# ScalarE's second LayerNorm of a block, issued one turn later behind the transposed-output copies

## The diff under test

`norm2(b)` is the same ScalarE instruction with the same waits. It stood at the end of turn b+1; it now stands in turn b+2, after the copies of `g0` and `g1` and before the third evacuation of a projection. On SyncE, the store of the sum of block i-2 takes the place in the middle of turn i at which x of block i-1 was reloaded to `XS`, and the reload goes to the end of the turn, where the store was. The last block's LayerNorm and store follow the loop.

```diff
@@ attn_sync
+        def store_x1(b):
+            s.wait_ge(p_x1, b + 1)
+            s.dma_start(out=dx1[b * 128 + 1:(b + 1) * 128 + 1, :],
+                        in_=XS[:]).then_inc(d_st, 16)
...
             if has(i + 3):
                 load_x(i + 3)
-            if has(i - 1):
-                if i - 1 >= 1:
-                    s.wait_ge(d_st, 16 * (i - 1))
-                s.dma_start(out=XS[:], in_=din["x"][(i - 1) * 128:i * 128, :]
-                            ).then_inc(d_xs, 16)
+            if has(i - 2):
+                store_x1(i - 2)
...
             if has(i - 1):
-                s.wait_ge(p_x1, i)
-                s.dma_start(out=dx1[(i - 1) * 128 + 1:i * 128 + 1, :],
-                            in_=XS[:]).then_inc(d_st, 16)
+                if i - 1 >= 1:
+                    s.wait_ge(d_st, 16 * (i - 1))
+                s.dma_start(out=XS[:], in_=din["x"][(i - 1) * 128:i * 128, :]
+                            ).then_inc(d_xs, 16)
+        store_x1(NB - 1)
@@ attn_scalar
+        def norm2(b):
+            q = 20 * (b % 2)
+            s.wait_ge(p_l2, b + 1)
+            if b >= 1:
+                s.wait_ge(p_x1, b)
+            s.activation(LN2[:], PS[:, 2560:3584], AF.Identity,
+                         bias=SA2[:, q + 16:q + 17],
+                         scale=SA2[:, q + 15:q + 16]).then_inc(a_ln2, 1)
...
             if wb:
                 tev("g1", i - 1, OGT[:, 1024:2048])
+            if has(i - 2):
+                norm2(i - 2)
             if pj:
                 evac(i + 1, 2)
...
-            if wb:
-                b = i - 1
-                q = 20 * (b % 2)
-                s.wait_ge(p_l2, b + 1)
-                if b >= 1:
-                    s.wait_ge(p_x1, b)
-                s.activation(LN2[:], PS[:, 2560:3584], AF.Identity,
-                             bias=SA2[:, q + 16:q + 17],
-                             scale=SA2[:, q + 15:q + 16]).then_inc(a_ln2, 1)
+        norm2(NB - 1)
```

## The program it belongs to

```python
# per sequence: x is [4096, 1024]; 16 heads, key size 64, value size 128
a = layernorm(x)
q, k, v, g = rope(a @ Wq), rope(a @ Wk), a @ Wv, a @ Wg
o = retention(q, k, v)              # decayed, causal, in chunks, with a state S
o = rms_norm(o) * g_norm_w * silu(g)
x = x + layernorm(o @ Wo)           # the second LayerNorm: this is the sum x1
h = silu(depthwise_conv3(bit_linear(layernorm(x), w1)))
y = x + layernorm(bit_linear(h, w2))
# bit_linear: activations rounded to 8 bits, weights to -1, 0, 1
```

## Baseline

| what | value |
| --- | --- |
| median of 3 runs | 2579.5 us (2570.36 to 2583.18) |
| profiled execution, span of its slowest core | 2574.5 us |
| spans of the 8 cores | 2557.3 to 2574.5 us |
| PE busy | 2117.6 us, 82% |
| DVE busy | 1674.4 us, 65% |
| ACT busy | 1302.6 us, 51% |
| POOL busy | 457.8 us, 18% |

### One profiled run, no edit

The page is one execution under the profiler, slowest core; times in us unless marked ns, Lnnn a source line. Parts: engine busy times, 40 slices in busy tenths (PEclk is TensorE's granted clock), DMA queues, the critical chain, the costliest instruction groups (busy, mean ns, idle before and its releaser), DMA issues. The chain is left out here.

```text
span 2574.5 us, 38026 instructions; the slowest of 8 cores (2557.3 to 2574.5 us)
## 1 busy us (share of the span) xinstructions
PE 2117.6 (82%) x11906; PEld 1068.4 (41%) x11906; DVE 1674.4 (65%) x2434; ACT 1302.6 (51%) x1888; POOL 457.8 (18%) x593
## 2 busy tenths in 40 slices
PE   0399999988999999989943587888878897979997
PEld 0144454444444444444422333343434443434553
DVE  0165566656656656767744676787868687778774
ACT  0266766555555555555523555554545454545441
POOL 0023233222222222323321001000111110100012
PEclk9799999999999999999975799998989999999998
DMA  9944442442343443443451001112121121111122
GB/s 164 144 129 132 148 142 101 146 144 97 138 154 98 138 144 109 144 144 123 135 202 59 25 25 43 28 40 49 50 50 50 25 58 42 49 41 33 34 50 65
DMA packets 89727, 237.66 MB, mean 92 GB/s; under 512 B 17321, under 2 KB 25769, under 8 KB 89275
## 3 DMA queue, kind: packets, MB, share of 16 engines
q1 hardware_dynamic: 69451, 193.28, 22.4%
q0 software_dynamic: 10864, 33.56, 8.2%
q10 hardware_dynamic: 9216, 8.39, 1.0%
HBM read 210.02 MB, written 41.95 MB: 98 GB/s over the span
## 5 line engine op out<-in xcount | busy, mean ns | idle before, releaser
L366 PE MATMUL PS<-WBIG,XT 128*128 128x512 bf16 x3072 | 756.1, 393 | 3.5 <-DMA WBIG<-wg 2.1
L1038 PE MATMUL PS<-WBIG 128*128 128x512 fp8e4 (+2 forms) x2112 | 506.2, 385 | 55.0 <-DVE WBIG L1189 55.0
L1021 PE MATMUL PS<-XQF,WBIG 128*128 128x512 bf16 (+2 forms) x2304 | 521.1, 375 | 21.0 <-DVE A L1183 20.5
L366 PEld LDWEIGHTS PS<-WBIG,XT 128*128 128x128 bf16 x3072 | 298.4, 101 | 320.5 <-issue 44.6
L1159 DVE SCALAR_TENSOR_TENSOR A<-PS,CW,A 128x510 f32<-128x510 f32 (+2 forms) x288 | 197.8, 687 | 246.2 <-ACT A L1082 245.0
L1038 PEld LDWEIGHTS PS<-WBIG 128*128 128x128 bf16 (+2 forms) x2112 | 226.0, 108 | 296.6 <-issue 85.6
L1021 PEld LDWEIGHTS PS<-XQF,WBIG 128*128 128x128 fp8e4 x2304 | 235.3, 103 | 264.9 <-issue 52.7
L1082 ACT ACTIVATE A<-PS,CB,CW 128x510 f32<-128x510 f32 (+2 forms) x288 | 208.4, 724 | 198.6 <-PE PS L1021 198.1
L452 PE MATMUL PS<-WBIG,OGT 128*128 128x512 bf16 x1024 | 242.8, 381 | 2.2 <-ACT OGT L572 1.4
L1094 ACT ACTIVATE WBIG<-A 128x510 bf16<-128x510 f32 (+2 forms) x288 | 165.8, 576 | 94.3 <-DVE A L1183 93.8
L1183 DVE SCALAR_TENSOR_TENSOR A<-PS,CW,A 128x510 f32<-128x510 f32 (+2 forms) x288 | 198.5, 689 | 17.6 <-DVE A L1159 0.5
(11 more groups left out here) (121 smaller groups left out, 2730.8 us busy)
## 6 DMA issues: line engine op xcount, KB each, us to landing
WST<-w1t SPq DMA_DIRECT2D x64, 512.0 KB, 5.9
WST<-w2t SPq DMA_DIRECT2D x64, 512.0 KB, 5.2
XL<-x SPq DMA_DIRECT2D x32, 512.0 KB, 7.0
XS<-x SPq DMA_DIRECT2D x32, 512.0 KB, 7.0
x1s<-XS SPq DMA_DIRECT2D x32, 512.0 KB, 3.1
X1L<-x1s SPq DMA_DIRECT2D x32, 512.0 KB, 3.6
FFO<-x1s POOLq DMA_DIRECT2D x24, 512.0 KB, 5.5
y<-FFO SPq DMA_DIRECT2D x24, 512.0 KB, 2.6
```

Of the source, the lines that this page charges most:

```text
L366: mm = t.matmul(bank(n % 3), XT[:, (b % 2) * D + c * 128: (b % 2) * D + (c + 1) * 128], W[:, c * wm + off:c * wm + off + 512], start=(c == ...
L1021: mm = t.matmul(hbank(st)[:, 0:n2], W1F[:, c * 4096 + k * 128: c * 4096 + (k + 1) * 128], xqf(w, c, 0, n2), start=(c == 0), stop=(c == 7))
L1038: mm = t.matmul(obank(o)[0:m, hf * 512:(hf + 1) * 512], ych(w, c, 128 * j, 128 * j + m), W2F[:, c * 1024 + hf * 512: c * 1024 + (hf + 1) * ...
```

## On the chip

Run time went down by 3.9%.

The changed kernel takes 2482.9 us (median of 4 runs, 2479.0 to 2518.56) where the kernel before, in 4 runs, takes 2581.34 us: a ratio of 0.9609, with a 95% interval of 0.9542 to 0.9676.

A forecast was written before the change was run, and what follows sets the result against it. TensorE was taken to set the pace in the attention stage. Some 115 us gained less 33 us back gave about 80 us, taken as 70: 2510 us predicted, between 2485 and 2555 us.

The forecast's parts named there:

- The wait and the clock: Attention stage, 23 turns: 3.3 us mean TensorE wait for ScalarE's copy and about 1.7 us slow matmuls go, some 115 us.
- The new wait: First output matmuls wait for the later LayerNorm to read its banks: 1.1 us per turn, 30 turns, 33 us back.
- the moved store: On SyncE, the store stops holding up weight loads queued behind it; counted as nothing.
- a loss of about 1 us each: Early turns of the attention stage, where nothing waited: only a loss of about 1 us remains.
- The discount of 10 us: Late turns: statistics sometimes come after the second copy and VectorE's waits may show, so about 80 us becomes 70.
- The sum of the prediction: Attention stage: some 115 us gained less 33 us for the wait at the output matmuls, about 80 us.

## Review

### Why the prediction was right in its cause and too small in its size

**The main cause.** The gain comes from the second half of the attention stage, the 22 turns in which weights are made ternary. ScalarE used to wait for the second LayerNorm's statistics (93.2 us in 22 turns) with the ready copy of the transposed output's first half behind it, and TensorE, whose transposes of the second half need that copy done, stood for it. On one core these 22 turns went from 855.2 to 770.5 us, and they hold 84.7 of that core's 97.3 us. TensorE's idle time in them fell from 73.5 to 28.2 us (45.3), and its busy time, for the same matmuls, from 781.7 to 742.3 us (39.4), because its granted clock rose from 0.94 to 0.99. Two orders had to change for that: ScalarE's, which put the copies first, and SyncE's, without which the gain is lost to late weight tiles.

**The wait and the clock: right.** The prediction counted 23 turns of 3.3 us of wait and 1.7 us of slow matmuls, 115 us. The trace gives 73.5 us of wait to remove and 39.4 us of clock, 112.9. That the clock's part is real was shown by leaving the wait and filling it: with 12 further matmuls in it in each of the 22 turns the granted clock stayed at 1.00 of 2.4 GHz, TensorE's own work shrank by 41.8 us, and the kernel took 2550.0 us against 2584.1, although it did more. After the old waits, 2.63 to 5.11 us, the next eight matmuls took 2.88 to 3.62 us in all 22 turns: part or all of them ran at the lower level, 1.2 GHz. In the changed kernel 20 of 22 waits, those of 0.63 to 1.96 us, were followed by eight in 1.89 us, and the other two, of 2.04 and 3.67 us, by eight in 3.13 and 3.62. The length of the wait alone does not settle it: with SyncE's new order alone three waits of 3.35 to 3.93 us were followed by eight in 1.89 us. The Trainium skill, "TensorE: Matmul & The Clock Gate", section "HAM oscillation — how this bites in real kernels", describes idle gaps between groups of matmuls that throttle the clock anew each time, and puts the loss at half of the throttled time. By that rule, as an estimate, a mean granted clock of 0.94 over 855.2 us costs 0.06 x 855.2 = 51 us, and the changed kernel's 0.99 over 770.5 us still costs 8, so that some 44 us lie between them. The trace agrees: it measures 39.4 us, and the rounding of each clock to two digits is worth 4 us.

**The new wait: right.** Expected were about 1.1 us in each of 30 turns, 33 us in all, because the output matmuls need the LayerNorm to have read its two banks. Measured: 35.0 us in 30 turns, though not evenly: 0.6 us in each of the seven early turns and 1.3 us on average in the 22 late ones.

**What failed: the moved store was counted as nothing.** The prediction said that the moved store would stop holding up the weight loads queued behind it on SyncE and counted nothing for that, without a reason. It also took it that nothing waited in the early turns, so that only a loss of about 1 us each would be left there. The kernel before shows otherwise, from 150 to 1290 us (us in total, times, longest us):

```profile
ACT WST L579 <- DMA WST<-w1t: 24.4, 7, 5.0
...
PE PS L405 <- ACT OSQ L566: 7.8, 6, 2.6
```

The store of the sum stood ahead of two weight loads in SyncE's program order, ScalarE took the first of these tiles late, and TensorE waited for ScalarE's output evacuations behind it: 8.0 us of idle time in the seven early turns. With SyncE's new order alone 0.2 us of it was left. In the changed kernel these turns pay 4.4 us for the new wait and still are 4.6 us shorter, not some 8 us longer, so the moved store, with the reload that took its place, is worth 9.0 us there (8.7 with SyncE's new order alone).

After the 30th turn it is worth about as much again. SyncE's last weight loads stand there behind the store in the kernel before, and ahead of it in the changed one; the 30th turn ends at 1288.4 and 1198.8 us:

```profile
1301.89 0.33 SPq L292 DMA_DIRECT2D x1s<-XS  x1
1302.31 1.21 SPq L222 DMA_DIRECT2D WST<-w2t  x2
...
1325.00 0.75 DVE L736 TENSOR_SCALAR GB<-WST,WSC 128x1024 bf16<-128x1024 f32 x1 [7.96 <-DMA WST<-w2t]
```

```profile
1201.27 4.58 SPq L222 DMA_DIRECT2D WST<-w2t  x2
...
1212.31 0.33 SPq L241 DMA_DIRECT2D x1s<-XS  x1
...
1227.13 0.75 DVE L743 TENSOR_SCALAR GB<-WST,WSC 128x1024 bf16<-128x1024 f32 x1 [1.02 <-DMA WST<-w2t]
```

The first of these loads went 13.9 us after the turn before, and 2.5 us after it in the changed kernel. VectorE, which makes these tiles ternary, waited 11.3 us for two of them before, and 1.0 us for one in the changed kernel. The scaling of the last block's output, which VectorE does behind these tiles and TensorE waits for, began 38.7 us after the 30th turn before and 30.4 us after it in the changed kernel; it began after 30.3 us with SyncE's new order alone, and after 37.2 and 39.0 us in the two other kernels with the old one, ScalarE's new order alone and the filled wait. From the end of that turn to the end of the kernel it took 1286.1 us before and 1278.4 us in the changed kernel. These two gains, 9.0 and 8.0 us, come from one execution of each kernel on one core.

**The store's move is also a condition of the whole sum.** The two halves of the change need each other. With ScalarE's new order alone the kernel took 2601.8 us, 0.7% more than before: the sum is later there, the store waits for it, the weight loads wait for the store, and ScalarE then stands 131.1 us for weight tiles (40.1 before) and TensorE 69.4 us for ScalarE. Beside ScalarE's new order, the moved store and reload are thus worth 2601.8 - 2479.7 = 122 us. Alone they gained nothing: 2601.5 us in one run, and 2575.3 us on the core that took 2574.5 before, because the wait for the copies stayed (96.5 us).

**The discount of 10 us: wrong.** The sum of the prediction was about 80 us; it was cut to 70 in case late statistics brought out VectorE's waits. The terms of that sum came out at 73.5 + 39.4 - 28.2 - 4.4 = 80.3 us, the last two being the new wait in the late and the early turns. Late statistics cost hardly more: the LayerNorm still waited 24.9 us for them, but TensorE's wait behind it is in the terms already. The discount, with 10.3 us, and the two gains of the moved store, 9.0 and 8.0 us, make up the 27.3 us between the 70 us predicted and the 97.3 us that the core gained. The time of 2482.9 us is 27 us under the 2510 predicted and 2 us below the range of 2485 to 2555.

### What to carry to other kernels

When an instruction is moved later on one engine, follow what it releases, to the store at the end of that chain, and ask what is queued behind this store in program order: here a good move lost 0.7% by itself and gained 3.9% with the store moved out of the way of the next loads. Order an in-order engine by which operand is ready first; work with a long chain ahead of it goes behind work that is ready, if its consumer can bear the delay. A repeated wait of TensorE is priced with the slow matmuls after it: here the clock was 39.4 of the 84.7 us gained in the 22 late turns.

### What was not expected of the hardware

With SyncE's new order the reload of x, and a further weight load, are issued 0.5 to 3 us behind the load of one weight tile, and that tile came later. VectorE waited 76.3 and 77.2 us for 16 such tiles in the two kernels with the new order, 4.8 us a tile, and 58.4, 60.4 and 65.2 us in the three with the old one, 3.7 to 4.1. It was not that VectorE asked for them earlier: it was ready 1.1 us after the load's issue both before and in the changed kernel, and began on the tile 4.7 us after the issue before and 6.0 us in the changed kernel (means of 16). VectorE takes the second LayerNorm's statistics behind these tiles, and with SyncE's order alone the 22 late turns were 16.4 us longer. The Trainium skill, "DMA: Bandwidth & Descriptors", section "Issuing engines are not separate DMA queues", says that DMAs started by ScalarE, SyncE or GpSimd run on the same 16 DMA engines and interleave with each other. A tile that comes later beside other loads agrees with that; that this is the cause was not tried here.
